# A fused attention stage written out without loops, with other places for its projections and for the experts' bias products

### What is the reference?

```python
x = x + xattn(layernorm(x), ctx, ctx)      # softmax(q k^T / sqrt(32)) v, k and v projected from ctx
x = x + attn(layernorm(x))                 # over a batch of 1: each position attends to itself only
logits = layernorm(x) @ W_gate             # then the experts, on the same layernorm(x)
top_w, top_idx = top_k(logits, 2); top_w = softmax(top_w)
combine = sum over k of one_hot(top_idx) * top_w
for e in range(8):
    h = gelu(xn @ W_in[e] + b_in[e])       # 512 -> 2048
    y = h @ W_out[e] + b_out[e]            # 2048 -> 512
    out = out + combine[..., e] * y
```

### Which lines change?

In the fused stage all 16 chunks are written out on TensorE, ScalarE and VectorE; the order of the outputs is v0, k0, v1, v2, v3, k1, k2, k3, of which the prologue makes the first five. The last three key groups of a chunk are made in double steps 0 to 2 of that chunk itself, and double steps 3 to 7 make the first five outputs of the next. The splits of chunk 1's context move from ahead of the first exponential into double steps 0 to 2, those of later chunks to double steps 3 to 6. In a double step without a projection one step's output products stand between the two score steps. In the expert stage the bias products come after expert 0's first hidden chunk, in other banks, and VectorE's adds onto x come in expert 0; the computation of the rows' places comes behind the low half of the gathered tokens.

```diff
-    OUTPUTS = [("v", 0), ("k", 0), ("v", 1), ("k", 1), ("v", 2), ("k", 2), ("v", 3), ("k", 3)]
-    first_banks = [proj[:, :], o[:, :]] + [s[r][:, h * NQ:(h + 1) * NQ] for r in range(SR) for h in range(2)]
+    OUTPUTS = [("v", 0), ("k", 0), ("v", 1), ("v", 2), ("v", 3), ("k", 1), ("k", 2), ("k", 3)]
+    AHEAD = 5
+    first_banks = [proj[:, :], o[:, :]] + [s[r][:, h * NQ:(h + 1) * NQ] for r in range(2) for h in range(2)]
+
+    def output_of(n, j):
+
+        m, k = n + (j + AHEAD) // DOUBLES, (j + AHEAD) % DOUBLES
+        return (m, *OUTPUTS[k]) if m < NCH else None
+
+    def splits_of(n, j):
+
+        if j < ET - 1:
+            return [(1, d) for d in ((0, 1), (2,), (3,))[j]] if n == 0 else []
+        return [(n + 2, j - ET + 1)] if j < 2 * ET - 1 and n + 2 < NCH else []
...
-                if isinstance(n, int) and n == 0 and step < 2:
-                    pe.wait_ge(k_lo_ready, NG - 1 + step)
-                    pe.wait_ge(v_ready, KT - 1 + step)
+                if n == 0 and step == 0:
+                    pe.wait_ge(v_ready, KT)
...
-            for (kind, i), bank in zip(OUTPUTS, first_banks):
-                project(0, 0, kind, i, bank, True)
-            rolled(pe, PAIRS, pair)
+            def outputs_behind(n, step):
+
+                if step >= 0:
+                    outputs(n, step)
+                elif n > 0:
+                    outputs(n - 1, step + STEPS)
+
+            for (kind, i), bank in zip(OUTPUTS[:AHEAD], first_banks):
+                project(0, kind, i, bank, True)
+            for n in range(NCH):
+                for j in range(DOUBLES):
+                    scores(n, 2 * j)
+                    if output_of(n, j):
+                        project(*output_of(n, j), proj[:, :], False)
+                    else:
+                        outputs_behind(n, 2 * j - 2)
+                    scores(n, 2 * j + 1)
+                    if output_of(n, j):
+                        outputs_behind(n, 2 * j - 2)
+                    outputs_behind(n, 2 * j - 1)
...
             act.wait_ge(a.biases, 16 * (1 + NG))
-            for (kind, i), bank in zip(OUTPUTS, first_banks):
-                keep(0, 0, kind, i, bank)
-            for d in range(ET):
-                split(1, 1, d)
-            rolled(act, PAIRS, pair)
+            for (kind, i), bank in zip(OUTPUTS[:AHEAD], first_banks):
+                keep(0, kind, i, bank)
+            for n in range(NCH):
+                for j in range(DOUBLES):
+                    exps(n, 2 * j)
+                    if output_of(n, j):
+                        keep(*output_of(n, j), proj[:, :])
+                    for m, d in splits_of(n, j):
+                        split(m, d)
+                    exps(n, 2 * j + 1)
...
-    bias_banks = [yp[:, :], tp[:, :]] + [hp[1][:, 2 * t:2 * t + 2, :].rearrange("p a n -> p (a n)") for t in range(2)]
+    bias_banks = [yp[:, :], tp[:, :]] + [turn[:, 2 * t:2 * t + 2, :].rearrange("p a n -> p (a n)") for t in range(2)]
...
             def output_biases():
 
+                pe.wait_ge(xg_hi_ready, 1)
...
-                if isinstance(n, int) and n == 1:
-                    pe.wait_ge(x_stands, QT)
...
+                if mc == 0 and isinstance(e, int) and e == 0:
+                    pe.wait_ge(x_stands, QT)
...
                 hidden(e, 0)
-                if not (isinstance(e, int) and e == 0):
+                if isinstance(e, int) and e == 0:
+                    output_biases()
+                    pe.wait_ge(joins_made, 1)
+                else:
                     join_parts(e - 1)
...
             gather()
-            output_biases()
-            pe.wait_ge(joins_made, 1)
             rolled(pe, NX, expert)
...
-                    if mc == 0 and not (isinstance(e, int) and e == 0):
+                    if mc == 0 and isinstance(e, int) and e == 0:
+                        dve.wait_ge(biased, 1)
+                        for t in range(QT):
+                            nc.vector.tensor_tensor(x_sb[:, t, :], x_sb[:, t, :], bias_banks[t], ALU.add).then_inc(x_stands, 1)
+                    elif mc == 0:
                         keep_tail(e - 1)
...
             split_in(0, 0)
-            place_rows()
             dve.wait_ge(lo_gathered, 1)
             nc.vector.tensor_copy(xg_lo[:, :, :], hp[0][:, :, 0:CAP]).then_inc(xg_lo_ready, 1)
-            dve.wait_ge(biased, 1)
-            for t in range(QT):
-                nc.vector.tensor_tensor(x_sb[:, t, :], x_sb[:, t, :], bias_banks[t], ALU.add).then_inc(x_stands, 1)
+            place_rows()
```

More of the change, by code:

```diff
@@ L267, in attend_stream @@
     DOUBLES = STEPS // 2
-    PAIRS = NCH // 2
     w_hi, w_lo, bk, c, c_loaded = a.w_hi, a.w_lo, a.bk, a.c[0], a.c_loaded[0]
@@ L284, in attend_stream, with slot @@
     o_done = p_used[PR - 1]
-    s_uses = [len(range(r, 4 * STEPS, SR)) for r in range(SR)]
-    s_last = [max(range(r, 4 * STEPS, SR)) for r in range(SR)]
-    OUTPUTS = [("v", 0), ("k", 0), ("v", 1), ("k", 1), ("v", 2), ("k", 2), ("v", 3), ("k", 3)]
-    first_banks = [proj[:, :], o[:, :]] + [s[r][:, h * NQ:(h + 1) * NQ] for r in range(SR) for h in range(2)]
+    OUTPUTS = [("v", 0), ("k", 0), ("v", 1), ("v", 2), ("v", 3), ("k", 1), ("k", 2), ("k", 3)]
[8 more added lines that the diff above has]
+        return [(n + 2, j - ET + 1)] if j < 2 * ET - 1 and n + 2 < NCH else []
+    def slot(n, step, pair):
+        use = 2 * (STEPS * n + step) + pair
+        return use % SR, use // SR
     def exped(n, step, pair):
@@ L311, in _, with project @@
         def _(pe):
-            def project(m, b, kind, i, bank, early):
+            def project(m, kind, i, bank, early):
+                b = m % 2
                 if kind == "v":
@@ L316, in project @@
                     if not early:
-                        pe.wait_ge(k_lo_ready, NG * m + i)
+                        if i < 2:
+                            pe.wait_ge(k_lo_ready, NG * m + i)
+                        else:
+                            pe.wait_ge(v_ready, KT * m + i)
                     if i == 0:
@@ L322, in project @@
                     if not early:
-                        pe.wait_ge(v_ready, KT * m + i + 1)
+                        if i == 0:
+                            pe.wait_ge(v_ready, KT * m + 1)
+                        elif i == 1:
+                            pe.wait_ge(v_ready, KT * (m + 1))
+                        else:
+                            pe.wait_ge(k_lo_ready, NG * m + i)
                 for part, (lhs, rhs) in enumerate(products):
@@ L332, in project, with scores @@
                 last.then_inc(v_done if kind == "v" else k_done, 1)
-            def scores(i, b, step):
-                n, g, t = 2 * i + b, step // KT, step % KT
+            def scores(n, step):
+                g, t = step // KT, step % KT
                 if t == 0:
                     pe.wait_ge(k_lo_ready, NG * n + g + 1)
-                if isinstance(n, int) and n == 0 and step < 2:
-                    pe.wait_ge(k_lo_ready, NG - 1 + step)
-                    pe.wait_ge(v_ready, KT - 1 + step)
+                if n == 0 and step == 0:
+                    pe.wait_ge(v_ready, KT)
                 for pair in range(2):
[L343 to L349, removed]
+                    before = 2 * (STEPS * n + step) + pair - SR
+                    if before >= 0:
+                        m, rest = before // (2 * STEPS), before % (2 * STEPS)
+                        pe.wait_ge(p_ready[rest // 2 % PR], exped(m, rest // 2, rest % 2))
                 for part, (keys, queries) in enumerate(((k_hi, q_hi), (k_lo, q_hi), (k_hi, q_lo))):
                     for j in range(HG):
-                        rows, r = slice(j * D, (j + 1) * D), ((b * STEPS + step) * 2 + j // 2) % SR
+                        rows, r = slice(j * D, (j + 1) * D), slot(n, step, j // 2)[0]
                         last = nc.tensor.matmul(s[r][:, j % 2 * NQ:(j % 2 + 1) * NQ], keys[rows, g, t * P:(t + 1) * P],
@@ L356, in scores, with outputs @@
                             last.then_inc(s_ready[r], 1)
-            def outputs(n, b, step):
-                g, t = step // KT, step % KT
+            def outputs(n, step):
+                b, g, t = n % 2, step // KT, step % KT
                 if t == 0:
@@ L370, in outputs, with keep @@
                 last.then_inc(p_used[step % PR], 1)
[L372 to L387, removed]
-            for (kind, i), bank in zip(OUTPUTS, first_banks):
-                project(0, 0, kind, i, bank, True)
-            rolled(pe, PAIRS, pair)
+            def outputs_behind(n, step):
[10 more added lines that the diff above has]
+                        project(*output_of(n, j), proj[:, :], False)
+                    else:
+                        outputs_behind(n, 2 * j - 2)
[3 more added lines that the diff above has]
+                    outputs_behind(n, 2 * j - 1)
             for step in (STEPS - 2, STEPS - 1):
-                outputs(NCH - 1, 1, step)
+                outputs(NCH - 1, step)
```

(47 more changed lines are left out.)

### What did one profiled run look like?

How to read it: one execution, slowest core, us unless ns; L and a number is a source line. 1 busy time by engine, 2 the same in 40 slices (tenths; PEclk the granted TensorE clock), 3 DMA queues, 4 the chain that set the end, 5 groups by cost and what they waited for, 6 DMA issues and landing times. The chain is left out here.

```text
span 1397.3 us, 22964 instructions
## 1 busy us (share of the span) xinstructions
PE 1291.0 (92%) x9274; PEld 806.2 (58%) x9274; DVE 982.6 (70%) x847; ACT 807.3 (58%) x950; POOL 49.2 (4%) x56
## 2 busy tenths in 40 slices
PE   5899999899989989989989999976879999999994
PEld 4655555455545545545545555423668787888783
DVE  5377888777868868868877787887535666676662
ACT  3477676676757757757667676663023544455551
POOL 0000000000000000000000000001010100011110
PEclk9899999999999999999999999998855999999998
DMA  4110100000100000010000100202613776667641
GB/s 161 50 31 1 31 19 13 32 1 31 31 2 31 10 23 31 1 32 18 14 32 1 31 1 1 96 12 97 223 67 114 231 258 220 214 216 253 208 128 41
DMA packets 52827, 105.09 MB, mean 75 GB/s; under 512 B 4232, under 2 KB 4360, under 8 KB 52720
## 3 DMA queue, kind: packets, MB, share of 16 engines
q1 hardware_dynamic: 49392, 96.26, 20.2%
q0 software_dynamic: 3344, 7.47, 2.2%
HBM read 95.25 MB, written 9.52 MB: 75 GB/s over the span
## 5 line engine op out<-in xcount | busy, mean ns | idle before, releaser
L469 DVE TENSOR_TENSOR p_sum<-p_sum,as_p 128x2048 f32<-128x2048 f32 x252 | 577.2, 2290 | 182.3 <-ACT as_p L422 181.6
L422 ACT ACTIVATE as_p<-as_s 128x1024 f32<-128x1024 f32 x512 | 496.4, 1023 | 149.4 <-PE as_s L353 149.3
L368 PE MATMUL as_o<-as_p,as_v 128*32 128x512 f32 x2048 | 246.0, 598 | 0.5 <-DVE o_acc L477 0.5
L353 PE MATMUL as_s<-as_q_hi,as_k_hi 32*128 32x512 f32 x1024 | 131.5, 502 | 40.3 <-issue 25.5
L353 PEld LDWEIGHTS as_s<-as_q_hi,as_k_hi 32*128 32x128 f32 x1024 | 50.0, 184 | 194.4 <-issue 193.3
L368 PEld LDWEIGHTS as_o<-as_p,as_v 128*32 128x32 f32 x2048 | 53.5, 109 | 124.8 <-issue 121.8
L353 PE MATMUL as_s<-as_q_lo,as_k_hi 32*128 32x512 f32 x1024 | 105.6, 397 | 0.0
L353 PE MATMUL as_s<-as_q_hi,as_k_lo 32*128 32x512 f32 x1024 | 105.2, 396 | 0.0
L1094 ACT ACTIVATE se_h<-se_hp,se_b_cur 128x160 f32<-128x160 f32 x128 | 43.3, 390 | 106.0 <-PE se_hp L1029 106.0
L1081 ACT ACTIVATE se_wi_hi<-ei_wi 128x2048 fp32r<-128x2048 f32 x32 | 61.1, 1909 | 65.7 <-DVE se_b_cur L1140 65.4
L1029 PEld LDWEIGHTS se_hp<-se_xg_hi,se_wi_hi 128*128 128x128 f32 x512 | 70.8, 200 | 29.6 <-issue 19.3
(11 more groups left out here) (240 smaller groups left out, 1642.7 us busy)
## 6 DMA issues: line engine op xcount, KB each, us to landing
ei_wi<-w_in SPq DMA_DIRECT2D x32, 1024.0 KB, 7.5
ei_wo<-w_out SPq DMA_DIRECT2D x32, 1024.0 KB, 5.6
as_c<-ctx_t SPq DMA_DIRECT2D x16, 1024.0 KB, 5.5
slots_scratch<-sa_blank POOLq DMA_DIRECT2D x1, 2605.0 KB, 18.7
pq_w<-xw_in SPq DMA_DIRECT2D x1, 2048.0 KB, 12.0
se_tokens<-slots_scratch SPq DMA_DIRECT2D x7, 256.0 KB, 5.4
x_sb<-x SPq DMA_DIRECT2D x4, 256.0 KB, 3.7
pq_wq<-xw_in SPq DMA_DIRECT2D x1, 1024.0 KB, 6.3
```

What stands on the lines that cost most here:

```text
L353: last = nc.tensor.matmul(s[r][:, j % 2 * NQ:(j % 2 + 1) * NQ], keys[rows, g, t * P:(t + 1) * P], queries[rows, g, :], start=(part == 0), ...
L368: last = nc.tensor.matmul(o[j * D:(j + 1) * D, :], v[b][:, t, feats], p[step % PR][:, j * NQ:(j + 1) * NQ], start=(t == 0), stop=(t == KT ...
L422: nc.scalar.activation(p[step % PR][:, pair * 2 * NQ:(pair + 1) * 2 * NQ], s[u % SR][:, :], ACT.Exp, scale=SCALE).then_inc(p_ready[step % ...
L469: nc.vector.tensor_tensor(sums, sums, p[step % PR][:, :], ALU.add).then_inc(p_summed[step % PR], 1)
```

### What were the times without the change?

| | |
|---|---|
| time, median of 3 runs | 1398.62 us (1395.69 to 1401.46) |
| profiled execution, its time | 1399.07 us |
| profiled execution, its span | 1397.3 us |
| TensorE matmul busy | 1291.0 us (92%) |
| TensorE weight load busy | 806.2 us (58%) |
| VectorE busy | 982.6 us (70%) |
| ScalarE busy | 807.3 us (58%) |
| mean granted TensorE clock | 0.951 |

### What was predicted before the run?

The prediction took TensorE to set the pace in the fused stage, with gaps only at loop turns. Gains of 37.7 + 5 + 2.7 + 3.5 = 49 us gave 1350 us, range 1340 to 1366, with 0.95 for faster by over 0.5%.

### Faster or slower?

The kernel now needs 2.8% less time.

The changed kernel takes 1360.2 us (median) against 1398.53 us before, 38.3 us less; the ratio is 0.9722, 95% interval 0.9696 to 0.9748. One of its four executions took 2449.48 us for a reason that no trace shows; it is left out, and the other three lie between 1358.68 and 1360.24 us.

What follows compares the result with a forecast made beforehand.

Steps and rivals of the forecast that it cites:

- Six turns at 6.28 us, 37.7 us: Fused stage, TensorE's loop turns: each costs 6.28 us, there are six, and code without loops loses all: 37.7 us gained.
- Scores begin earlier, 5 us: Start: three key groups leave the prologue; of about 9 us lost around the first exponentials some 4 stay, 5 us gained.
- The last chunk, five double steps at 5.0 us, 2.7 us gained: Last chunk: of seven double steps without a projection, at 5.0 us with 1.28 us gaps, five stay; 2.7 us gained.
- The experts, 3.5 us: Before the experts: TensorE's 2.9 us idle less 0.9, so 2.0 us, perhaps more from an earlier full clock: 3.5 us.
- Nothing elsewhere: Stages between the last chunk and the experts: the forecast's sum has no term for them.
- The rival, code run once must be fetched, 1450 us: Fused stage: each of 16 chunks pays a turn's 6.28 us for fetching, 100 us on top, some 1450 us; slower given 0.03.
- The sum of 49 us: Whole kernel: gains of 37.7 (turns), 5 (start), 2.7 (last chunk) and 3.5 us (experts), so 1350 us.
- the last chunk's sign: Last chunk: forecast as a gain, of 2.7 us.

### Why was the prediction right in its direction and 10 us off?

The main cause of the measured outcome is TensorE's own way back at the turns of its loop. In the kernel before it stood still for 4.66 to 5.36 us at each of five turns, and then ran its first products at the lower of its two clocks (1.2 instead of 2.4 GHz; 0.80 us for four that take 0.50). With this loop alone written out and all else left, the kernel took 1365.93 us against 1395.93, 30.0 us less, where the whole change gained 38.3; with ScalarE's and VectorE's loops alone written out it took 1392.96 us, with the gaps in place.

Step by step:

- *Six turns at 6.28 us, 37.7 us.* The mechanism was right, the term mis-sized. One turn was measured and multiplied by a count of waits. The count held a wait of 0.29 us at the start of the last pair, which stands there without the loop too, and the five true turns cost 6.2 to 8.0 us each, that wait included. The traces give 33.2 us for the turns, and 2.5 us more that by the code belong to score banks that no longer start over with each pair; timed alone, the three loops written out gained 28.6 us. The time outside the span rose from 1.8 to some 4 us with TensorE's longer program, which no row of a span can show.
- *Scores begin earlier, 5 us.* Right, as far as one trace of each shows. Of the 8.9 us lost between the prologue and the first output products (15.4 us less 6.6 of products), 4.3 us are left. This stretch varies: with the old order of the last chunk put back, which leaves it alone, it ended 2.9 us earlier.
- *The last chunk, five double steps at 5.0 us, 2.7 us gained.* This step failed: these double steps were taken over at their old pace, though the diff gives them another order. It cost 6.5 us instead, 9.2 us off the forecast. With output products ahead of the second scores, TensorE stood 8.1 us for VectorE to empty the output bank, the scores behind came late, and a double step took 6.9 us. With the old order put back and nothing else, the double steps took 5.0 to 5.2 us, and the kernel 1351.05 us, some 7 us less than the change as made by the ratios of both to the kernel before.
- *The experts, 3.5 us.* Half right. The idle time fell from 2.9 to 1.0 us, as counted. The full clock did not come earlier against the work: hidden products and bias products ran at the lower clock up to expert 0's first output, before and after. The trace gives 1.5 us in all.
- *Nothing elsewhere.* Missed, and by luck in the right direction: the stages between, without a change, took 4.3 us less. Their first products found the full clock (3.64 us in place of 5.34). They found it too with only the loops written out, and did not with the old order of the last chunk put back in the changed kernel; over six traces these stages took 91.2 to 96.0 us, and the cause stays open.
- *The rival, code run once must be fetched, 1450 us.* The price did not come: in 791 us of code without loops the instruction queue moved 50 packets of 16 KB, and TensorE was busy for all 791 us.

The sum of 49 us set against the 41.0 us of the spans: the turns and banks 2.0 less, the last chunk 9.2 less, the experts 2.0 less, the start 1.0 more, the other stages 4.3 more. Some 2 us more went outside the span. So the time came inside the forecast's range with the last chunk's sign wrong, and in part by luck.

That TensorE stands because the loop's first instructions have to be brought in again is borne out by the traces, though no run changed the fetch alone. At each of the five turns three 16 KB packets come on the instruction queue within 8 us, one of them inside the gap; elsewhere in this stage they lie 10 to 22 us apart, and with TensorE's loop alone written out the clusters go together with the gaps. The expert loop, 282 products and as many weight loads per turn, has no wait for issue, and in the kernel before that queue moved nothing from 1127 to 1339 us, over five of this loop's ways back; the loop over pairs, 832 and 832, has a wait at each way back. The Trainium skill, "Runtime: NRT & Kernel Launch", section "Instruction fetch mechanics", states that prefetch only runs ahead in order, and that a branch to a place outside the part held must fetch it before the engine goes on; in a straight run it calls the cost of the next page "mostly hidden". The traces agree on both: 4.66 to 5.36 us at the turns, and no gap in the code written out.

### What carries over to other kernels?

When a bound engine's trace has a gap for issue at each turn of a long loop, write out that engine's loop first, and alone: here that gained 30.0 us, all three loops together 28.6, and the loops on the two engines with slack nothing clear of noise. Look at the instruction queue of the DMA view as well: here packets crowded at the very turns where the engine stood. Count each gap's own length before multiplying, and look at the branch that leaves the loop apart from those that go back. When a diff changes the order on an engine where another one sets the pace, take nothing over from the old pace: ask what the moved instruction waits for, and who waits behind it.

### What did the hardware show that was not expected?

The part of the time outside the span is not constant: 1.68 to 1.83 us with TensorE's loop in place, 3.93 to 4.53 us with it written out. A loop does not always save fetching: the loop over pairs had its instructions brought in again turn after turn (59 packets of 16 KB from 65 to 850 us, 49 with TensorE's loop written out), while the shorter loop over experts ran for over 200 us without one. And the same stages, unchanged, took 91.2 to 96.0 us over six traces: their first products ran at a granted clock of 1.00 in some and 0.68 in others, though the clock in the last chunk ahead of them was full in runs of both kinds. What decides it stays open.
